# Splitting work of an eight-core decoder kernel moved between GpSimd, VectorE and ScalarE, and its norms computed in fewer steps

## The edit

The hi and lo parts and the gates of layer 0's blocks are given to other engines: ScalarE takes the sigmoid straight from PSUM without the clip, VectorE multiplies it by the gate clipped at 7, limits the product to its value at 7 and multiplies by up; VectorE also makes the whole lo part of d, and GpSimd the hi part of d. The index loads stay on GpSimd. In F1 and for X1k, X1v, A1q0 and A1q1 ScalarE makes hi and VectorE lo. The norms' variance steps go to VectorE, with one power step left on GpSimd for each tile; for A1 the two norms in a row become one formula. The mixture that selects the core's own rows is taken after all four tiles, and its transposes later. Two context tiles are split on ScalarE first, and one weight load of SyncE goes behind two stores. The diff is cut: blank lines, an import and changed call forms of `ln_pool` are left out.

```diff
@@ -335,18 +337,18 @@
         ON_POOL = ("A1o0", "A1o1", "X1o", "F1h0", "F1h1", "F1h2", "F1d0")
-        ON_SCALAR = ("X1v", "X1ki", "A1kv", "A1q0", "A1q1")
+        ON_SCALAR = ("X1k", "X1v", "X1ki", "A1kv", "A1q0", "A1q1")
         def hi_sem(chunk):
-            if chunk.startswith("F0") or chunk in ON_SCALAR:
-                return "w_hi_a"
-            return "w_hi_p" if chunk in ON_POOL else "w_hi"
+            if chunk in ON_POOL or chunk.startswith("F0d"):
+                return "w_hi_p"
+            return "w_hi_a" if chunk.startswith(("F0", "F1")) or chunk in ON_SCALAR else "w_hi"
         def when_hi(chunk):
             return when(hi_sem(chunk), chunk)
         def lo_sem(chunk):
-            on_vector = chunk.startswith(("F0a", "F0b", "F1d")) or chunk in ("X1k", "X1ki", "X1q", "A1kv")
+            on_vector = chunk.startswith(("F0", "F1")) or chunk == "X1q" or chunk in ON_SCALAR
             return "w_lo_v" if on_vector and chunk not in ON_POOL else "w_lo"
         def by_index(chunk):
...
@@ -420,16 +422,8 @@
             act.wait_ge(*when(raw_sem(chunk), chunk))
             if slot_free(chunk):
                 act.wait_ge(*filled(slot_free(chunk)))
-            act.activation(slot_view(chunk)[:, 0], raw_place(chunk)[1], ACT.Copy).then_inc(
+            act.activation(slot_view(chunk)[:, 0, 0:blocks_of(chunk)], raw_place(chunk)[1], ACT.Copy).then_inc(
                 *split_mark(hi_sem(chunk), chunk, None))
-        def split_lo_half(eng, chunk, half):
-            eng.wait_ge(*when_hi(chunk))
-            kb = slice(2 * half, 2 * half + 2)
-            dst, hi = slot_view(chunk)[:, 1, kb], slot_view(chunk)[:, 0, kb].bitcast(F32)
-            eng.tensor_tensor(dst, raw_place(chunk)[1][:, kb], hi, ALU.subtract).then_inc(
-                *mark(lo_sem(chunk), (chunk, "first") if half == 0 else chunk))
         def split_lo(eng, chunk, part=None, hi_whole=False):
             n, cols = blocks_of(chunk), columns(part)
...
@@ -497,7 +491,18 @@
             v.wait_ge(*when(*x_key[t]))
             v.bn_stats(st6[:, t, :], X[:, t, :]).then_inc(*mark("v_step", ("bn", (s, t))))
             v.wait_ge(*when("v_step", ("bn", (s, t))))
-            v.bn_aggr(mv[:, t, :], st6[:, t, :]).then_inc(*mark("mv", (s, t)))
+            v.bn_aggr(mv[:, t, :], st6[:, t, :]).then_inc(*mark("v_step", ("mv", (s, t))))
+            v.wait_ge(*when("v_step", ("mv", (s, t))))
+            var, square = mv[:, t, 1:2], rs[:, 1, t:t + 1]
+            if s == "A1":
+                least = 1e-24 / D
+                v.tensor_scalar(square, var, least, least * 1e-5, ALU.mult, ALU.add).then_inc(
+                    *mark("v_step", ("least", (s, t))))
+                v.wait_ge(*when("v_step", ("least", (s, t))))
+                v.tensor_scalar(square, square, var, None, ALU.max).then_inc(*mark("mv", (s, t)))
+            else:
+                v.tensor_scalar(square, var, 1e-5, None, ALU.add).then_inc(*mark("mv", (s, t)))
         def ln_xn(v, s, t, tiles):
             v.wait_ge(*when("rs", (s, t)))
...
@@ -515,33 +520,10 @@
         def ln_lo(v, s, t):
             turned_lo(v, (s, "T", t), XT[:, 1, :, t * P:(t + 1) * P], XT[:, 0, :, t * P:(t + 1) * P])
-        def ln_pool(pool, s, tiles):
-            tt = slice(tiles[0], tiles[-1] + 1)
-            n_tiles = len(tiles)
-            pool.wait_ge(*when("mv", (s, tiles[-1])))
-            var = mv[:, tt, 1]
-            half, mhalf, mone = (cs(n).broadcast_to([P, n_tiles]) for n in ("half", "mhalf", "mone"))
-            def link(n, ins):
-                ins.then_inc(*mark("rs_step", (s, tiles[0], n)))
-                pool.wait_ge(*when("rs_step", (s, tiles[0], n)))
-            link(0, pool.tensor_scalar(rs[:, 1, tt], var, 1e-5, None, ALU.add))
-            last = pool.tensor_tensor(rs[:, 0, tt], rs[:, 1, tt], mhalf, ALU.pow)
-            if s == "A1":
-                link(1, last)
-                link(2, pool.tensor_scalar(rs[:, 2, tt], var, float(D), None, ALU.mult))
-                link(3, pool.tensor_tensor(rs[:, 3, tt], rs[:, 2, tt], half, ALU.pow))
-                link(4, pool.tensor_tensor(rs[:, 2, tt], rs[:, 3, tt], rs[:, 0, tt], ALU.mult))
-                link(5, pool.tensor_scalar(rs[:, 3, tt], rs[:, 2, tt], 1e-12, None, ALU.max))
-                link(6, pool.tensor_tensor(rs[:, 2, tt], rs[:, 3, tt], mone, ALU.pow))
-                link(7, pool.tensor_tensor(rs[:, 3, tt], rs[:, 2, tt], rs[:, 0, tt], ALU.mult))
-                last = pool.tensor_scalar(rs[:, 0, tt], rs[:, 3, tt], float(D) ** 0.5, None, ALU.mult)
-            s_, by = mark("rs", (s, tiles[-1]))
-            last.then_inc(s_, by)
-            for t in tiles[:-1]:
-                counts.place("rs", (s, t), counts.at[("rs", (s, tiles[-1]))])
+        def ln_pool(pool, s, t):
+            pool.wait_ge(*when("mv", (s, t)))
+            pool.tensor_tensor(rs[:, 0, t:t + 1], rs[:, 1, t:t + 1], cs("mhalf"), ALU.pow).then_inc(*mark("rs", (s, t)))
         def ln_ready(pe, s, t):
             pe.wait_ge(*freed((s, "T", t)))
...
@@ -1128,11 +1110,8 @@
                     ins.then_inc(*frees(("X0", "a", t, h)))
                 if t:
                     gated_lo(t - 1)
-                if t == 1:
-                    split_hi(v, "X1k")
-                if t == 2:
-                    split_lo(v, "X1k")
                 if t >= 2:
+                    split_lo(v, ("X1k", "X1v")[t - 2])
                     x1_dve_context(v, t - 2)
             for t in range(2):
                 add_to_x(v, t, ("X0", "y", t))
...
@@ -1181,8 +1160,9 @@
                 act.activation(PB[:, 2 + t % 2, :], PB[:, t % 2, :], ACT.Sigmoid).then_inc(*mark("sigm", t))
                 if t:
                     gated_hi(t - 1)
-                if t == 2:
-                    split_hi_act(act, "X1v")
+                if t in (1, 2):
+                    split_hi_act(act, ("X1k", "X1v")[t - 1])
+                    x1_act_context(act, t - 1)
             gated_hi(NT - 1)
             for t in range(2):
                 ln_hi(act, "F0", t, "X0")
...
@@ -1200,10 +1180,8 @@
                     pool.wait_ge(*freed(("X0", "a", t, h)))
                 pool.tensor_tensor(XN[:, t % 2, :], XN[:, t % 2, :], PB[:, 2 + t % 2, :], ALU.mult).then_inc(
                     *mark("gated", t))
-                if t == 2:
-                    split_lo(pool, "X1v")
             for t in range(NT):
-                ln_pool(pool, "F0", [t])
+                ln_pool(pool, "F0", t)
         def load_context(sp, s, c, tile):
             sp.dma_start(grid(CT[:, c % 2, :]), a["ctxT"][:, :, tile * P:(tile + 1) * P]).then_inc(*mark(f"ct{c % 2}", (s, c), 16))
...
@@ -1403,6 +1381,8 @@
                 pool.wait_ge(*when("xn", ("F0", t)))
                 for k in range(2):
                     n = k * NT + t
+                    if n == NT + 1:
+                        x1_pool_norm(pool, 3)
                     pool.indirect_dma_start(XD, bass.IndirectOffsetOnAxis(ap=spot_i[:, n:n + 1], axis=0), PB[:, 4 + t, :],
                                             None).then_inc(*mark("rows_sent", (k, t), 16))
...
@@ -1455,7 +1435,9 @@
                                    op0=ALU.mult, op1=ALU.add).then_inc(*mark("bias", 0))
-        G0, S0, U0 = 0, 1, 2
+        T0, S0, U0 = 0, 1, 2
+        GLU_TOP = 7.0 / (1.0 + math.exp(-1.702 * 7.0))
         def x_tile(b):
             return lambda hl, kb: XT[:, hl, kb, b % 2 * P:(b % 2 + 1) * P]
...
@@ -1544,19 +1526,23 @@
             x1_pe_context(pe, TEXT_JOBS + 1, "k")
             x1_pe_turn(pe, TEXT_JOBS)
+        def gate_up(b, h):
+            return bank(("F0", "u", b, h)).rearrange("p (m i c) -> p m i c", m=2, i=2)
         def f0_dve_gate(v, b, h):
             key = ("F0", "u", b, h)
-            ps = bank(key).rearrange("p (m i c) -> p m i c", m=2, i=2)
             v.wait_ge(*filled(key))
-            v.tensor_scalar(half_of(G0, h), ps[:, :, 0, :], 7.0, None, ALU.min).then_inc(*mark("gate_min", (b, h)))
-            v.tensor_scalar(half_of(U0, h), ps[:, :, 1, :], -6.0, 8.0, ALU.max, ALU.min).then_inc(*frees(key))
+            v.wait_ge(*when("sig", (b, h)))
+            v.tensor_scalar(half_of(U0, h), gate_up(b, h)[:, :, 1, :], -6.0, 8.0, ALU.max, ALU.min)
+            v.scalar_tensor_tensor(out=half_of(T0, h), in0=gate_up(b, h)[:, :, 0, :], scalar=7.0, in1=half_of(S0, h),
+                                   op0=ALU.min, op1=ALU.mult).then_inc(*frees(key))
         def f0_dve_act(v, b, h):
-            v.wait_ge(*when("glu", (b, h)))
             v.wait_ge(*freed(("F0", "u", b, h)))
             if b >= 2:
                 v.wait_ge(*filled(("F0", "aT", b - 2)))
-            v.tensor_tensor(half_of(3 + b % 2, h), half_of(U0, h), half_of(S0, h), ALU.mult).then_inc(*mark("act_f", (b, h)))
+            v.scalar_tensor_tensor(out=half_of(3 + b % 2, h), in0=half_of(T0, h), scalar=GLU_TOP, in1=half_of(U0, h),
+                                   op0=ALU.min, op1=ALU.mult).then_inc(*mark("act_f", (b, h)))
```

(127 more changed lines are left out.)

## The program it belongs to

```python
def _L0_ffn_ref(h, router_weight, router_bias, gate_up_proj, gate_up_proj_bias, down_proj, down_proj_bias):
    logits = h @ router_weight.T + router_bias
    top_vals, top_idx = jax.lax.top_k(logits, 2)
    top_w = jax.nn.softmax(top_vals, axis=-1)
    scores = jnp.zeros_like(logits).at[jnp.arange(T)[:, None], top_idx].set(top_w)
    gate_up = jnp.einsum('th,ehj->etj', h, gate_up_proj) + gate_up_proj_bias[:, None, :]
    gate, up = gate_up[..., ::2], gate_up[..., 1::2]
    gate = jnp.minimum(gate, 7.0)
    up = jnp.clip(up, -7.0, 7.0)
    act = (up + 1.0) * gate * jax.nn.sigmoid(gate * 1.702)
    expert_out = jnp.einsum('eti,eih->eth', act, down_proj) + down_proj_bias[:, None, :]
    return jnp.einsum('te,eth->th', scores, expert_out)

# L1 attention, its first lines, on the layer norm of x
norm = jnp.linalg.norm(x, axis=-1, keepdims=True)
x_n = x / jnp.maximum(norm, 1e-12) * DIM ** 0.5 * gamma

# L1 experts, for each of the two choices k, and one shared expert beside them
h = jax.nn.silu(xs @ w1[e].T) * (xs @ w3[e].T)
routed = routed + h @ w2[e].T
```

## Baseline

| | before |
|---|---|
| time, median of 3 runs | 866.63 us (860.45 to 869.93) |
| the profiled execution's own time | 869.12 us |
| its span (slowest core) | 867.0 us |
| spans of the eight cores | 840.7 to 867.0 us |
| mean granted clock, slowest core | 0.882 |
| PE busy | 704.1 us (81%) |
| DVE (VectorE) busy | 572.0 us (66%) |
| ACT (ScalarE) busy | 316.6 us (37%) |
| POOL (GpSimd) busy | 367.5 us (42%) |

### Profiler output for the unedited kernel

One profiled execution on the slowest core, in us unless ns is written; L12 is line 12 of the kernel. 1 busy time (PEld: TensorE's weight loads), 2 busy tenths in 40 slices (PEclk: granted clock), 3 DMA queues, 4 the chain that ended last, 5 costly groups with the idle time before them and its releaser, 6 DMA issues. The chain is left out here.

```text
span 867.0 us, 9247 instructions; the slowest of 8 cores (840.7 to 867.0 us)
## 1 busy us (share of the span) xinstructions
PE 704.1 (81%) x3151; PEld 492.7 (57%) x3151; DVE 572.0 (66%) x791; ACT 316.6 (37%) x514; POOL 367.5 (42%) x250
## 2 busy tenths in 40 slices
PE   7957999999998964789998788602858995999777
PEld 4843445578876743566665556401724462777555
DVE  6864236456389744689888888447436459882996
ACT  1112335712231412466575555300214413653201
POOL 6622203123234140466799996364253025240651
PEclk8968559999998977999999999855978996999979
DMA  6478149122033135998777767441293431812431
GB/s 175 146 218 205 52 121 289 56 74 74 1 121 122 53 118 173 303 307 288 265 266 284 256 232 245 176 133 40 82 241 98 105 81 66 214 70 103 141 115 67
DMA packets 53037, 133.88 MB, mean 154 GB/s; under 512 B 6992, under 2 KB 26960, under 8 KB 43392
## 3 DMA queue, kind: packets, MB, share of 16 engines
q1 hardware_dynamic: 46528, 103.15, 39.5%
q0 software_dynamic: 4304, 26.22, 8.7%
q10 hardware_dynamic: 2160, 3.93, 1.2%
HBM read 112.41 MB, written 19.66 MB: 152 GB/s over the span
## 5 line engine op out<-in xcount | busy, mean ns | idle before, releaser
L449 PE MATMUL PSUM<-WR,XT 128*128 128x512 f32 (+1 forms) x744 | 184.7, 401 | 5.4 <-issue 3.7
L449 PEld LDWEIGHTS PSUM<-WR,XT 128*128 128x128 f32 x744 | 139.3, 196 | 39.4 <-issue 9.7
L438 POOL TENSOR_TENSOR WR<-RAW,WR 128x2048 fp32r<-128x2048 f32 (+1 forms) x22 | 75.9, 3462 | 80.1 <-DVE WR L416 79.6
L466 PE MATMUL PSUM<-ident,PB 128*128 128x128 f32 x300 | 48.5, 298 | 71.7 <-DVE PB L512 40.8
L449 PE MATMUL PSUM<-WR,SRC 128*128 128x512 f32 x336 | 88.6, 420 | 2.3 <-DVE XT L476 1.6
L466 PEld LDWEIGHTS PSUM<-ident,PB 128*128 128x128 f32 x300 | 35.6, 149 | 84.9 <-DVE PB L512 42.7
L449 PEld LDWEIGHTS PSUM<-WR,SRC 128*128 128x128 f32 x336 | 66.6, 203 | 18.1 <-issue 4.4
L1559 DVE TENSOR_TENSOR PB<-PB 128x256 f32<-128x256 f32 x30 | 68.1, 2270 | 10.1 <-POOL PB L1755 9.4
L1755 POOL TENSOR_TENSOR PB<-PB 128x256 f32<-128x256 f32 x30 | 50.0, 1668 | 43.2 <-ACT PB L1663 42.9
L825 DVE TENSOR_REDUCE nmx<-PSUM 128x1 f32<-128x384 f32 (+3 forms) x48 | 28.2, 601 | 57.8 <-PE PSUM L745 57.6
L471 ACT ACTIVATE XT<-PSUM 128x512 fp32r<-128x512 f32 x49 | 27.8, 596 | 79.9 <-PE PSUM L466 79.6
(11 more groups left out here) (304 smaller groups left out, 1473.2 us busy)
## 6 DMA issues: line engine op xcount, KB each, us to landing
RAW<-weights_in SPq DMA_DIRECT2D x36, 1024.0 KB, 7.0
Q<-weights_in SPq DMA_DIRECT2D x6, 1024.0 KB, 6.0
CT<-ctxT_in SPq DMA_DIRECT2D x17, 256.0 KB, 3.7
AO<-weights_in SPq DMA_DIRECT2D x4, 1024.0 KB, 7.0
ROW<-weights_in SPq DMA_DIRECT2D x4, 1024.0 KB, 7.4
f_rows_in<-idle_rows SPq DMA_DIRECT2D x2, 1920.0 KB, 10.0
QS<-f_rows_in SPq DMA_DIRECT2D x15, 256.0 KB, 6.2
f_rows_out<-PB ACTq DMA_DIRECT2D x15, 256.0 KB, 4.7
```

The source lines that it names most:

```text
L438: eng.tensor_tensor(dst, raw_place(chunk)[1][:, :, cols], hi, ALU.subtract).then_inc(*split_mark(lo_sem(chunk), chunk, part))
L449: ins = pe.matmul(dst, lhs(l, kb), rhs(r, kb), start=first and kb == 0 and n == 0, stop=last and kb == blocks - 1 and n == 2)
L466: ins = pe.transpose(ps[:, g * P:(g + 1) * P], src[:, g * P:(g + 1) * P], ident[:])
```

## Timing with the edit

Change in run time: -7.6%.

The kernel after the change takes 797.87 us (median of 4 runs, 796.63 to 803.08) against 863.98 us (median of 4) of the kernel before: a ratio of 0.924, 95% interval 0.9168 to 0.9311, so 66 us less. The forecast was 838 us, with 824 us as its lower end. The direction was right; the gain is more than twice the 26 to 31 us forecast. In some executions the cores of one die show a lower granted clock and take longer: the ratios leave these out, while the median times include them.

The account below looks back on a forecast made before the run. VectorE, slowed by GpSimd's port use, was taken to bound the expert blocks. Gains of about 10 and 2 (blocks), 11 (norms), 6 (last experts) and 2 us (elsewhere) sum to 31, 836 us; 2 us kept back gives 838, range 824 to 854.

Parts of the forecast that it names:

- What bounds the blocks before: 15 expert blocks: VectorE sets the pace, multiplies slowed to 2.33 us by GpSimd holding the memory port; TensorE waits 17.3 us.
- The blocks' period: Layer 0's expert blocks: period falls from 12.9 to 12.1 us, about 10 us gained.
- 1 us for the hi copy on GpSimd: Expert blocks: about 1 us added to VectorE's 10.9 us when GpSimd's 1.9 us hi copy meets the second multiply.
- TensorE's need: Expert blocks after the change: about 11.5 us per block, three products of 3.4 us with bias and the transposes.
- VectorE's need: Expert blocks after: six short operations of about 0.45 us, 1.4 us turned rows, 6.8 us lo copies: 10.9 us.
- 2 more at the end: End of the last expert block: 2 us gained besides the shorter period's about 10 us.
- Elsewhere 2 us: Rest of the kernel: shorter norms and lo copies taken from GpSimd give 2 us.
- The norms ahead of the keys: 570 to 607 us: GpSimd chains of 4 to 5 us shrink to one step each; 11 us gained.
- The last experts: Period of 8 us falls to TensorE's 5.3 us, hi parts on ScalarE and nothing on GpSimd; 6 us gained.
- a floor: Last experts: 162 matmuls on TensorE remain as a lower limit, with the gain put at 6 us.
- The way in which it could end slower: Expert blocks: hi copy stalls VectorE 1.9 us each, turned rows and weights come late; 14 us a block, 878 us.

## Review

### Why the prediction had the direction and not the size

The main cause of the 66 us is the expert blocks of layer 0: the time from the first to the last block's output fell from 183.9 to 154.0 us, 30 of the 69 us that the stages gained. With the gates' path alone put back (the multiply of gate and sigmoid on GpSimd, VectorE's clip ahead of the sigmoid, a lo copy ahead of VectorE's last multiply) this stage took 182.4 us and the kernel 816.8 us instead of 797.9. The prediction had the place and the mechanism, and sized the blocks at a third.

- **What bounds the blocks before.** The prediction said that VectorE sets the pace, because GpSimd holds the memory port under its activation multiplies. Right in kind. VectorE's two-input multiply (0.41 us alone) took 2.33 us beside GpSimd's copies, and GpSimd's gate (0.73 us alone) took 2.6 us beside VectorE's lo copy: each engine waits for the other's whole instruction. Operations of VectorE with one input in PSUM kept their 0.41 us beside GpSimd's hi copy. The Trainium skill, page "SBUF — State Buffer", section "SBUF: two separate sides", has the port pair that VectorE and GpSimd share as an exclusive lock: between a VectorE instruction with two SBUF inputs and a GpSimd one that reads SBUF, the first to start has it for its whole length and the other waits. The traces agree: with the gates put back, a multiply begun within 0.1 us of GpSimd's 1.89 us copy takes 2.08 us and ends 0.3 us behind it.
- **The blocks' period, the step that failed.** The prediction added VectorE's durations to 10.9 us, added 1 us for the hi copy on GpSimd, and had a period of 12.1 us, from 12.9 (its sum is 11.9). The period is 10.95 us, from 13.1 in the mean (12.6 in the first five, mostly 13.7 in the blocks with indexed loads). After the change TensorE is busy for 40.00 of 40 us at a granted clock of 1.00. Three errors lie in this. TensorE's need was put at 11.5 us, though its own terms give about 11.0; it is 3 x 3.37 us (start to start of a product with its bias) and 2 x 0.42 us for transposes, 10.95 us, at a clock that no longer falls. VectorE's need was added from durations of 0.41 and 0.69 us where short instructions start 0.33 and 0.6 us apart. And the 1 us for meeting the hi copy was added to the period; it is there (the multiply takes 0.84 us in the mean), but TensorE does not wait for it: its wait before the transposes is 0.0 us. So 30 us came where 10, with 2 more at the end, were forecast.
- **Gates or split.** The prediction did not separate the two. With the down chunk's split alone put back (hi part on ScalarE, lo part on GpSimd) the stage took 168.1 us; with the gates' path alone put back 182.4 us; with both as before 183.9 us. The gates are on a round trip (VectorE, ScalarE, GpSimd, VectorE, TensorE's transposes) in which a hand-over can meet a long copy on the same port. While that trip is there, taking the lo part from GpSimd gives 1.5 us. Without it, it gives 14.1 us, of which 13.7 us lie in the nine periods where GpSimd also issues indexed weight loads: there its half copies come late and TensorE waits for them. In the first five periods the blocks ran near TensorE's pace even with the lo part on GpSimd (55.7 us against 54.7).
- **Elsewhere 2 us: the step that was missed.** The prediction gave everything outside the blocks, the norms ahead of the keys and the last experts 2 us. The stretch from the router's product to the first block's product fell by 12.7 us, from 56.9 to 44.2. With the three orders alone put back (a context norm behind eight scattered stores on GpSimd, a lo part late on VectorE, a weight load ahead of two key stores on SyncE) it took 56.7 us. With the norm alone put back it took 51.1 us. The prediction read the orders in the diff and priced none of them, although TensorE's waits of 7.4 and 10.0 us stood in the trace there before; they are 0.9 and 6.1 us after.
- **The norms ahead of the keys.** 11 us forecast, 10.3 us measured in that stage (50.7 to 40.4). The reason was only partly right: the chains of GpSimd steps, put back alone, cost 4.2 us, since VectorE has other work while they run. The rest is put down to the other changes there, which were not separated.
- **The last experts.** 6 us forecast, 14.9 us measured (64.3 to 49.4); with the splits alone put back the stage took 64.1 us. The mechanism was right, the size was off. The period of 8 us became 4.35 us, not 5.3: the starts of the experts' products lie at 763.78, 768.11, 772.46 and 776.80 us. Twelve and six matmuls and two transposes take 2.9 + 1.6 + 0.4 us and overlap at their ends. Even 5.3 us would have given over 10 us in four periods; the prediction took that off again as "a floor" of 162 matmuls, without working the floor out.
- **The way in which it could end slower** (the hi copy stalling VectorE by its full length, 14 us a block) did not come: the multiplies took 0.84 us in the mean over their two halves, 0.43 us over their own length, and the blocks ran at TensorE's pace.

TensorE in the last experts, after (timeline; the product of each expert, its transposes and the down product before it):

```profile
768.11 2.90 PE L443 MATMUL PSUM<-WR,XT 128*128 128x512 f32 x12
770.85 0.38 PE L2502 MATMUL PSUM<-ident,PB 128*128 128x128 f32 x2
770.99 1.63 PE L443 MATMUL PSUM<-WR,SRC 128*128 128x512 f32 x6
772.46 2.91 PE L443 MATMUL PSUM<-WR,XT 128*128 128x512 f32 x12
```

and VectorE in the same stage, whose subtractions of 128x1024 have their own length again (1.22 us, where one beside GpSimd's copy took 5.45 us before):

```profile
766.04 2.28 DVE L432 TENSOR_TENSOR QS<-RAW,QS 128x2048 fp32r<-128x2048 f32 x1
768.24 1.22 DVE L432 TENSOR_TENSOR WR<-MR,WR 128x1024 fp32r<-128x1024 f32 x1
```

### What to carry to other kernels

Where an elementwise step goes round several engines and one of them shares a port with another, look at what each hand-over can meet, not at the step's own length: a path with a 0.7 us multiply on GpSimd in it cost 28 us over 15 blocks here (182.4 against 154.0 us). When the waits go, price the stage at the floor of the engine that is left, from starts of undisturbed instructions and at the clock it will have, not from sums of durations. And price a change of order by the waits that the trace shows at that place: two of them fell from 17.4 us together to 7.0, and the stage by 12.7 us. Last, look at what else the engine that gives up work has to do: the same copy was worth little in blocks where GpSimd had nothing else, and most of 14 us where it also issued loads.

### What was not expected of the hardware

GpSimd's issue of an indirect DMA takes 0.95 us alone and 2.2 to 2.6 us when it starts beside a lo copy of VectorE. In the kernel before:

```profile
498.31 2.28 DVE L438 TENSOR_TENSOR KS<-RAW,KS 128x2048 fp32r<-128x2048 f32 x1
...
498.86 2.59 POOL L395 DMA_INDIRECT RAW<-weights_in,more_i  x1 [0.76 <-issue]
```

The issue ends 0.9 us behind the copy, as if it had begun only then. That it waits for the same port is likely, but was not tried.

The spread of layer 0's attention, 104 to 126 us for one program in one execution, was also larger than thought: it is large enough to hide a 12 us change of a later stage in the slowest core's time.
